# A gated cross-attention block on one core: in the feed-forward stage, batch 0 is narrowed in fp32, and work around it is placed anew

### Which function is being tuned?

```python
# x (4, 512, 256), ctx (4, 1601, 256), 16 heads of 16
x = x + tanh(g_xattn[0]) * xattn(layernorm(x), ctx, ctx, mask, Wq, bq, Wk, bk, Wv, bv, Wo, bo)
# the feed-forward stage; weights are alpha * sign(w), alpha = mean(|w|) of a row; gelu is exact
h = gelu(einsum('bsd,hd->bsh', layernorm(x), bw1) + b1)         # 256 -> 1024
x = x + tanh(g_ffn[0]) * (einsum('bsh,dh->bsd', h, bw2) + b2)   # 1024 -> 256
```

### What does the change do?

Batch 0's hidden activations are kept whole in fp32 (`h0`, laid over the space of `hT` buffer 0), and its narrowing multiplies them with an fp32 copy of the signs (`w2f`, made by one ScalarE copy): 32 fp32 matmuls of 128x256 in place of 96 bf16 ones. Its rounding, subtractions and middle parts are gone. TensorE's order becomes: transpositions(0), (1), widen(0), widen(1), project, narrow(0) tiles 0 and 1, transpositions(2), narrow(0) tiles 2 and 3, widen(2), narrow(1) tiles 0 and 1, transpositions(3), narrow(1) tiles 2 and 3, widen(3), narrow(2), narrow(3). VectorE's and ScalarE's orders follow it. GpSimd's additions of `b2` begin after the split of batch 1, and the last batch's normalisation moves from VectorE to GpSimd. The wait for the stores of heads and sums moves from GpSimd at the end of `attention` to the DMA queue's engine at the start of `finish`.

```diff
--- before
+++ after
@@ -316,7 +316,7 @@
         scored, exps, summed, out_kept = sem("scored"), sem("exps"), sem("summed"), sem("out_kept")
-        out_stored = [sem("out_stored0"), sem("out_stored1")]
+        out_stored = w["out_stored"]
         max_scored, max_taken, wait_carrier = sem("max_scored"), sem("max_taken"), sem("wait_carrier")
@@ -696,8 +696,6 @@
                         last.then_inc(xb_ready, 1)
-                for stored in out_stored:
-                    pool.wait_ge(stored, B * NG // 2 * 32)
@@ -1195,14 +1193,6 @@
-def layernorm_scales(nc, v, mean_var, rstd, var_ready, std_ready, step, base, index):
-    nc.vector.tensor_scalar(rstd[:, :, 0], mean_var[:, :, 1], LN_EPS, None, ALU.add).then_inc(var_ready, 1)
-    v.wait_ge(std_ready, index + 1)
-    nc.vector.reciprocal(rstd[:, :, 1], rstd[:, :, 0]).then_inc(step, 1)
-    v.wait_ge(step, base)
@@ -1227,6 +1217,9 @@
+        whole = hT[:, 0, :, :, :].rearrange("p a f s -> p (a f s)").bitcast(F32)
+        h0, w2f = whole[:, 0:FC * S].rearrange("p (f s) -> p f s", f=FC), whole[:, FC * S:FC * S + FC * D]
         ps_y = es.enter_context(nc.psum_tensor("ps_y", [P, 2, S], F32))
@@ -1234,6 +1227,7 @@
         scaled, projected, xb_ready, x1_ready = sem("scaled3"), sem("projected"), sem("xb_ready3"), sem("x1_ready3")
+        rstd_ready, w2_ready = sem("rstd_ready"), sem("w2_ready")
         ln_step, var_ready, std_ready, xn_ready = sem("ln_step3"), sem("var_ready3"), sem("std_ready3"), sem("xn_ready3")
@@ -1244,6 +1238,8 @@
             def _(sp):
+                for stored in w["out_stored"]:
+                    sp.wait_ge(stored, B * NG // 2 * 32)
                 sp.dma_start(sums[:, :], sums_d[LAST, :, :].rearrange("h s -> (h s)").rearrange("(p c) -> p c", p=P)).then_inc(sums_in, 16)
@@ -1269,14 +1265,22 @@
-                add_b2(0)
                 pool.wait_ge(x_in, 16)
...
                 last.then_inc(xb_ready, 1)
-                for b in range(1, B):
+                pool.wait_ge(h_lo, FC)
+                for b in range(LAST):
                     add_b2(b)
-                for b in range(B):
+                pool.wait_ge(rstd_ready, 1)
+                for t in range(QT):
+                    nc.gpsimd.tensor_scalar(xn_last[:, t, :], x1_last[:, t, :], mean_var[:, t, 0:1], rstd[:, t, 1:2],
+                                            ALU.subtract, ALU.mult).then_inc(xn_ready, 1)
+                add_b2(LAST)
+                store(0)
+                store(1)
+                for b in range(2, B):
                     store(b)
@@ -1296,31 +1300,38 @@
-                def round_mid(n):
-                    b, f = n // FC, n % FC
+                def round_mid(b, f):
+                    n = (b - 1) * FC + f
                     act.wait_ge(h_rest, n + 1)
...
-                split_xT(0)
-                for b in range(B):
-                    if b + 1 < B:
-                        split_xT(b + 1)
+                def gelu(b):
                     if b >= 2:
...
                     for f in range(FC):
-                        n = b * FC + f
-                        act.wait_ge(hidden, n + 1)
+                        n = (b - 1) * FC + f
+                        act.wait_ge(hidden, b * FC + f + 1)
                         if n >= RING_H:
                             act.wait_ge(h_rest, n - RING_H + 1)
-                        nc.scalar.activation(h[:, f % RING_H, :], ps_h[:, f % RING_H, :], ACT.Gelu, bias=b1_s[:, f:f + 1],
+                        dst = h[:, f % RING_H, :] if b else h0[:, f, :]
+                        nc.scalar.activation(dst, ps_h[:, f % RING_H, :], ACT.Gelu, bias=b1_s[:, f:f + 1],
                                              scale=w["a1"][:, f:f + 1]).then_inc(gelu_ready, 1)
-                        if f:
-                            round_mid(n - 1)
-                    round_mid(b * FC + FC - 1)
-                    if b == 1:
-                        act.wait_ge(var_ready, 1)
-                        nc.scalar.activation(rstd[:, :, 0], rstd[:, :, 0], ACT.Sqrt).then_inc(std_ready, 1)
+                        if b and f:
+                            round_mid(b, f - 1)
+                    if b:
+                        round_mid(b, FC - 1)
+                split_xT(0)
+                split_xT(1)
+                gelu(0)
+                nc.scalar.activation(w2f, w["w2T"].rearrange("p f d -> p (f d)"), ACT.Copy).then_inc(w2_ready, 1)
+                gelu(1)
+                act.wait_ge(var_ready, 1)
+                nc.scalar.activation(rstd[:, :, 0], rstd[:, :, 0], ACT.Sqrt).then_inc(std_ready, 1)
+                for b in range(2, B):
+                    split_xT(b)
+                    gelu(b)
@@ -1343,10 +1354,7 @@
                     v.wait_ge(ln_step, 2 * QT)
-                    layernorm_scales(nc, v, mean_var, rstd, var_ready, std_ready, ln_step, 2 * QT + 1, 0)
-                    for t in range(QT):
-                        nc.vector.tensor_scalar(xn_last[:, t, :], x1_last[:, t, :], mean_var[:, t, 0:1], rstd[:, t, 1:2],
-                                                ALU.subtract, ALU.mult).then_inc(xn_ready, 1)
+                    nc.vector.tensor_scalar(rstd[:, :, 0], mean_var[:, :, 1], LN_EPS, None, ALU.add).then_inc(var_ready, 1)
@@ -1358,34 +1366,33 @@
-                def h_low(n):
-                    b, f = n // FC, n % FC
-                    v.wait_ge(h_mid, n + 1)
+                def h_low(b, f):
+                    v.wait_ge(h_mid, (b - 1) * FC + f + 1)
                     nc.vector.tensor_tensor(hT[:, b % 2, 2, f, :], hrest[:, f % RING_H, :], hT[:, b % 2, 1, f, :], ALU.subtract).then_inc(h_lo, 1)
...
                     for f in range(FC):
-                        n = b * FC + f
-                        v.wait_ge(gelu_ready, n + 1)
+                        n = (b - 1) * FC + f
+                        v.wait_ge(gelu_ready, b * FC + f + 1)
                         if f == 0 and b >= 2:
...
                         if f > 1:
-                            h_low(n - 2)
+                            h_low(b, f - 2)
                         if n >= RING_H:
...
                         nc.vector.tensor_tensor(hrest[:, f % RING_H, :], h[:, f % RING_H, :], hT[:, b % 2, 0, f, :], ALU.subtract).then_inc(h_rest, 1)
-                    h_low(b * FC + FC - 2)
-                    h_low(b * FC + FC - 1)
-                def add_up(b):
+                    h_low(b, FC - 2)
+                    h_low(b, FC - 1)
+                def add_up(b, tiles):
...
                         v.wait_ge(y_out[b % 2], b // 2 * 16)
-                    for t in range(QT):
+                    for t in tiles:
                         v.wait_ge(added, b * QT + t + 1)
@@ -1394,24 +1401,29 @@
                 nc.vector.reciprocal(recips[:, :], sums[:, :]).then_inc(recips_ready, 1)
-                for b in range(B):
-                    if b + 1 < B:
-                        split_xT(b + 1)
-                    if b == 1:
-                        scale_heads()
-                    split_h(b)
-                    if b == 1:
-                        layernorm()
-                    if b:
-                        add_up(b - 1)
-                add_up(B - 1)
+                split_xT(1)
+                scale_heads()
+                split_h(1)
+                layernorm()
+                add_up(0, (0, 1))
+                v.wait_ge(std_ready, 1)
+                nc.vector.reciprocal(rstd[:, :, 1], rstd[:, :, 0]).then_inc(rstd_ready, 1)
+                split_xT(2)
+                add_up(0, (2, 3))
+                split_h(2)
+                add_up(1, (0, 1))
+                split_xT(3)
+                add_up(1, (2, 3))
+                split_h(3)
+                add_up(2, range(QT))
+                add_up(3, range(QT))
...
                     pe.wait_ge(scaled, 1)
-                    pe.wait_ge(x_rest, 3 * DC)
+                    pe.wait_ge(x_rest, 2 * DC)
                     for t in range(QT):
@@ -1421,7 +1433,10 @@
                         pe.wait_ge(xn_ready, QT)
-                    if b:
+                    if b == 2:
+                        pe.wait_ge(x1_ready, QT)
+                    elif b:
                         pe.wait_ge(x_rest, b * DC)
@@ -1439,27 +1454,37 @@
-                def narrow(b):
-                    pe.wait_ge(h_lo, (b + 1) * FC)
-                    for t in range(QT):
+                def narrow(b, tiles):
+                    if b:
+                        pe.wait_ge(h_lo, b * FC)
+                    else:
+                        pe.wait_ge(gelu_ready, FC)
+                        pe.wait_ge(w2_ready, 1)
+                    for t in tiles:
                         if b * QT + t >= 2:
                         for f in range(FC):
+                            if b == 0:
+                                last = nc.tensor.matmul(ps_y[:, t % 2, 0:D], h0[:, f, t * P:(t + 1) * P], w2f[:, f * D:(f + 1) * D],
+                                                        start=f == 0, stop=f == FC - 1)
```

(20 more changed lines are left out.)

### Where does the old version spend its time?

One profiled execution on the slowest core, in us unless ns is written; L12 is line 12 of the kernel. 1 busy time (PEld: TensorE's weight loads), 2 busy tenths in 40 slices (PEclk: granted clock), 3 DMA queues, 4 the chain that ended last, 5 costly groups with the idle time before them and its releaser, 6 DMA issues. The chain is left out here.

```text
span 1018.7 us, 16080 instructions
## 1 busy us (share of the span) xinstructions
PE 871.4 (86%) x4883; PEld 363.1 (36%) x4960; DVE 716.6 (70%) x2488; ACT 565.9 (56%) x1044; POOL 275.1 (27%) x342
## 2 busy tenths in 40 slices
PE   4268489999995898999989999999888998868887
PEld 2125244343232343432324433322222333334556
DVE  1559288778884676878857776888688881369774
ACT  2200255666664556667645566766576767747440
POOL 9317134424100444141014343210000142060100
PEclk9569699999997999999989999999799999979999
DMA  7454932123814321238153110570701400020001
GB/s 244 121 145 86 166 112 75 48 63 91 133 25 97 116 81 48 61 75 143 32 114 115 33 41 7 109 138 2 184 5 50 150 15 12 1 75 1 21 22 42
DMA packets 50751, 78.97 MB, mean 78 GB/s; under 512 B 13245, under 2 KB 40001, under 8 KB 49217
## 3 DMA queue, kind: packets, MB, share of 16 engines
q1 hardware_dynamic: 45480, 67.37, 28.1%
q0 software_dynamic: 2528, 7.25, 2.1%
q10 hardware_dynamic: 2648, 3.20, 1.0%
HBM read 58.04 MB, written 19.55 MB: 76 GB/s over the span
## 5 line engine op out<-in xcount | busy, mean ns | idle before, releaser
L820 DVE CUSTOM_DVE_ANT_0 junk<-ps,bias 128x401 bf16<-128x401 f32 (+1 forms) x1024 | 535.0, 573 | 172.5 <-PE ps L1129 168.6
L782 ACT ACTIVATE probs<-ps 128x512 f32<-128x512 f32 (+1 forms) x832 | 446.2, 601 | 276.0 <-PE ps L1152 214.7
L1129 PE MATMUL ps<-kst,qst 112*128 112x401 bf16 (+1 forms) x1024 | 347.4, 345 | 42.6 <-DMA qst<-qparts_d 16.8
L1152 PE MATMUL ps<-qst,kst 128*128 128x512 bf16 (+1 forms) x759 | 289.9, 387 | 36.1 <-issue 13.5
L1169 PE MATMUL ps<-probs,vals 128*32 128x512 f32 (+1 forms) x1664 | 223.7, 610 | 3.0 <-ACT probs L782 3.0
L1129 PEld LDWEIGHTS ps<-kst,qst 112*128 112x128 bf16 x1024 | 100.5, 98 | 316.0 <-DVE cmax L820 231.8
L1152 PEld LDWEIGHTS ps<-qst,kst 128*128 128x128 bf16 (+1 forms) x832 | 83.5, 101 | 137.4 <-ACT probs L782 62.9
L820 DVE DVE_READ_ACCUMULATOR2_ANT cmax<- 128x1 f32 x1024 | 84.3, 82 | 0.0
L632 POOL TENSOR_SCALAR kp<-kf 128x512 bf16<-128x512 f32 (+1 forms) x31 | 41.2, 1328 | 144.6 <-ACT kf L746 123.4
L643 POOL DMA_DIRECT2D heads_d<-outs x16 | 9.9, 621 | 222.4 <-DVE outs L835 222.4
L1169 PEld LDWEIGHTS ps<-probs,vals 128*32 128x32 f32 (+1 forms) x1664 | 32.9, 108 | 63.5 <-issue 39.6
(11 more groups left out here) (148 smaller groups left out, 646.0 us busy)
## 6 DMA issues: line engine op xcount, KB each, us to landing
kst<-kparts_d SPq DMA_DIRECT2D x30, 400.2 KB
kparts_d<-kp SPq DMA_DIRECT2D x108, 64.0 KB
qst<-qparts_d SPq DMA_DIRECT2D x96, 64.0 KB
kst<-kparts_d SPq DMA_DIRECT2D x30, 200.1 KB
c_s<-in_ctx_dram SPq DMA_DIRECT2D x11, 512.0 KB, 4.1
m_s<-in_mask_BxSxS_ik_dram SPq DMA_DIRECT2D x12, 401.0 KB, 4.6
m_s<-in_mask_BxSxS_ik_dram SPq DMA_DIRECT2D x12, 399.5 KB, 4.7
heads_d<-outs POOLq DMA_DIRECT2D x16, 256.0 KB, 2.5
```

The lines of the kernel that those rows point to most:

```text
L782: nc.scalar.activation(probs[0:r, tile % PR, h, :], ps[0:r, BANK_S + n % RING_S, :], ACT.Exp, scale=SCALE).then_inc(exps, 1)
L820: nc.vector.tensor_tensor_reduce(junk[:, n % RING_C, 0:cn], ps[:, BANK_C + n % RING_C, 0:cn], bias[:, b % 2, qt, c0:c0 + cn], 1.0, LOWEST, ...
L1129: nc.tensor.matmul(ps[:, BANK_C + n % RING_C, 0:cn], qst[g][0:MAX_ROW, h, qt * P:(qt + 1) * P], kst[g][0:MAX_ROW, h, c0:c0 + cn], start=Tr ...
L1152: last = nc.tensor.matmul(ps[0:r, bank, :], kst[g][:, h, kt * P:kt * P + r], qst[g][:, h, :], start=True, stop=not mixed)
```

### What were the times without the change?

| | |
|---|---|
| measured, median of 3 (lowest to highest) | 1023.47 us (1023.32 to 1026.55) |
| the profiled execution's own time | 1020.54 us |
| its span in the profile | 1018.7 us |
| mean granted TensorE clock | 0.939 |
| TensorE matmul busy | 871.4 us (86%) |
| VectorE busy | 716.6 us (70%) |
| ScalarE busy | 565.9 us (56%) |
| GpSimd busy | 275.1 us (27%) |

### Faster or slower?

Faster: a run takes 1.4% less time than it did.

The changed kernel takes 1009.64 us (median of 4 runs, 1006.18 to 1011.68) against 1023.39 us (median of 4, 1020.21 to 1026.55). The ratio is 0.986, 95% interval 0.982 to 0.991. The profiled execution took 1007.83 us, with a span of 1005.9 us and a mean granted clock of 0.943.

What follows compares the result with a forecast made beforehand. TensorE alone was taken to bound the feed-forward stage: 93.7 us of work, 13.7 less than before, minus 1.5 us of waits, plus 1.5 us from an earlier start, gives 13.7 us gained: 1010.0 us, range 1006.5 to 1014.5.

Steps and rivals of the forecast that it cites:

- both holes: Feed-forward stage before the change: TensorE idles 4.3 us during batch 0's split and 4.9 us during the last batch's layernorm.
- TensorE alone would bound the stage: Feed-forward stage: every later split has a narrowing or widening beside it, leaving 93.7 us of TensorE work.
- batch 0's split leaving VectorE: Start of the feed-forward stage: without that split on VectorE, widen(1) follows widen(0) at once; before, TensorE idled 4.3 us.
- 1.5 us of waits: Feed-forward stage: 1.5 us set against the gain, as GpSimd's twelve additions slow VectorE in the layernorm and `add_up(0)`.
- the late `y_step`: Feed-forward stage: `y_step` may come late, counted within the 1.5 us of short waits.
- TensorE's work: Feed-forward stage: widenings, three bf16 narrowings, project, batch 0's fp32 products and two later transpositions, 93.7 us, 13.7 less than before.
- The 32 fp32 products: Batch 0's narrowing: at 0.45 us each they cost 14.5 us, about 3.9 more than the split form.
- The first two widenings: Start of the feed-forward stage: 10.9 us for the first widening and 10.3 for the next.
- The late transpositions: Feed-forward stage: two later transpositions at about 1.0 us each, an estimate from 1.94 us at the slow start.
- The moved wait: Between attention and feed-forward: moving the wait for the stores starts the stage 1.5 us earlier; most of the gap stays.
- small holes: Batches 2 and 3 before the change: smaller holes, with matmuls right behind a hole at a granted clock near 0.78.
- The other side: Feed-forward stage: unbroken TensorE work granted only 0.78, 94 us become 120, kernel about 1035 us; slower given 0.03.

### Why was the prediction right, and where its account was off?

**The result.** The prediction was 1010.0 us with a gain of 13.7 us in the feed-forward stage and its start; 1009.64 us was measured, and the trace shows 13.42 us there. Below, widen(b) and narrow(b) are the widening and the narrowing of batch b, and the stage runs from TensorE's first transposition to the end of the last narrowing.

**The main cause.** TensorE no longer waits for VectorE between the first widening and widen(2): that stretch went from 55.95 to 45.78 us after the stage's first transposition, 10.2 of the 13.4 us. Before, TensorE stood idle 4.2 us in the middle of the second widening (the split of batch 0 and that of batch 2's input stood in VectorE's queue) and 4.9 us ahead of the third tile of the first narrowing (the last batch's layernorm and normalisation stood ahead of `add_up`). After, neither hole is there. VectorE's timeline shows why for the second one. Before, from the layernorm's start over the normalisation to the first `add_up` operation:

```profile
942.55 1.65 DVE L1337 SCALAR_TENSOR_TENSOR x<-ps_xt,gate,x 128x256 f32<-128x256 f32 x4
...
946.88 1.38 DVE L1348 TENSOR_SCALAR xn<-x,mean_var,rstd 128x256 f32<-128x256 f32 x4
948.17 0.42 DVE L1390 TENSOR_TENSOR y<-ps_y,a2row 128x256 f32<-128x256 f32 x1
```

and after:

```profile
933.07 1.65 DVE L1348 SCALAR_TENSOR_TENSOR x<-ps_xt,gate,x 128x256 f32<-128x256 f32 x4
...
936.64 0.41 DVE L1397 TENSOR_TENSOR y<-ps_y,a2row 128x256 f32<-128x256 f32 x1
```

The layernorm starts 33.7 instead of 42.1 us after the first transposition, and `add_up` follows its start by 3.57 instead of 5.62 us. The 9.1 us of holes are not the whole account of the 10.2. The matmuls behind the two holes had run at a granted clock of 0.78 and took some 2.8 us longer than at 1.00, and that is gone too; the fp32 narrowing costs some 3.3 us more than the split one; and 1.0 us is not gained but moved, since the transpositions of batch 3 now stand behind widen(2). The prediction named both holes and said that TensorE alone would bound the stage, and it does: 95.6 us from first widening to last narrowing, with 2.04 us idle (1.76 + 0.28).

**Which part earned it.** The prediction began with batch 0's split leaving VectorE, and had the second widening follow the first at once because of it. The new order with the late additions is the main cause and nearly suffices alone: with it, and batch 0 split as before, the stretch to widen(2) was 46.3 us, 9.65 of the 10.17 us gained. The difference of 0.5 us to the changed kernel is less than the 0.9 us by which two traces of the same instructions differed there. With the fp32 form alone in the old order the stretch was 50.5 us. The two parts overlap: once TensorE has no holes, a further microsecond off VectorE is worth nothing there. How much of the new order's value hangs on a detail, the kernel with split and new order but early additions on GpSimd shows: 51.15 us, so with the split on VectorE the late additions are worth 4.85 us, and with the fp32 form they are worth nothing (45.6 early, 45.78 late). In the old order with the split, late additions alone gave 0.5 us in one run, less than that scatter. In the new order the fp32 form and the late additions buy the same time twice.

**GpSimd's additions.** The prediction charged 1.5 us of waits, because GpSimd's additions would slow the layernorm and `add_up(0)`, and because `y_step` might come late. The size was near (2.04 us idle) and the late `y_step` was right, but the place of the slowing was wrong: the layernorm's eight first operations took what they took before, beside the additions, and the delay came one batch later. GpSimd's twelve additions (9.53 us) and its normalisation (5.01 us) pushed its last four additions (3.40 us) onto the start of batch 2's split. There a VectorE cast took 0.86 instead of 0.43 us, and in the run with the same instructions but the wait put back one took 2.22 us. With the additions of batches 0 to 2 early, the last four ended ahead of the split, the cast took 0.43 us and the hole fell from 1.76 to 0.78 us. The Trainium skill, "GPSIMD Engine Reference", section "1. Specifications", says that GpSimd shares its SBUF interfaces with VectorE, in contention with instructions in a two-port mode or with two SBUF inputs. The traces agree as to two inputs: an addition of two SBUF tiles took up to 0.58 instead of 0.43 us beside GpSimd, while the multiplication that reads PSUM kept its 0.41 to 0.42 us in the same stretch. The cast has one input in SBUF and was slowed all the same; in which mode it ran, no trace here shows.

**The terms of the sum.** TensorE's work was put at 93.7 us and was 93.6 (95.6 less 2.04), but three terms missed in ways that nearly cancelled, which is luck. The 32 fp32 products took 2 x 6.91 = 13.8 us, not 14.5: the price came from 8 products in 3.62 us, which hold the time of the last one's end, and in a longer run one costs 0.43 us. The first two widenings took 21.9 us together (904.93 to 926.80), not 10.9 + 10.3 = 21.2, because TensorE's clock rose later at their start: 0.55 over the first 3.07 us, where the kernel before had 0.80 over 3.01 us. The late transpositions within the first narrowing cost 0.87 us, not 1.0.

**The moved wait.** The wait for the stores, moved from GpSimd at the end of the attention part to the DMA queue's engine, was predicted at 1.5 us and measured at 1.66 us: with that wait alone put back, the time from the last store's issue to the first transposition was 5.38 us again, from 3.72. The rest of the gap is not that wait.

**The second half.** The prediction spoke of small holes and a clock near 0.78 behind them, and counted all narrowings at full speed afterwards. The hole inside the second narrowing went from 2.53 to 1.76 us, but only because the transpositions of batch 3 now fill 1.04 us of it: from the start of the narrowing to its third tile it was 7.93 us before and is 8.04 us after. So the whole gain behind widen(2) is that the 48 matmuls behind the hole took 5.40 instead of 7.08 us. That 1.68 us is not safely the change's: with only the additions moved, one run of the kernel before had the same hole of 2.53 us and took 5.41 us behind it, and the changed kernel with the wait put back took 7.07 us. So some 11.7 of the 13.4 us are the change's, with nearly 1 us of scatter between traces, and 1.7 us may be chance; that the time came within 0.4 us of the forecast is in part luck.

**The other side.** The prediction's way to a slower kernel was that unbroken work would be granted only 0.78. It did not happen: behind the first 3 us of the first widening everything was granted 1.00, to the end of the last narrowing.

### What carries over to other kernels?

When two engines take turns, write down each one's queue ahead of the point where the other waits, and move what is not needed by that point behind it. That gave most here (9.65 of 10.2 us), at no cost in arithmetic. Cutting work from the waiting side's supplier is worth only what reordering has left; test the parts alone, since gains that close the same hole don't add. In these traces GpSimd's operations cost least beside a stretch where VectorE is idle or reads PSUM, and that stretch moves when VectorE's work changes.

### What did the runs show of the hardware?

The same hole did not always cost the same clock. Behind a hole of TensorE in the second narrowing, 48 matmuls took 5.40 us (holes of 0.78, 1.58 and 1.76 us), 5.41 (2.53, twice), 7.08 (2.53), 7.07 (2.29) and 7.07 us (2.91). By stretches (busy time of TensorE, its weight loads, VectorE, ScalarE and GpSimd, then the granted clock), in the kernel with batch 0 split in the new order:

```profile
962.69:965.59 2.90, 0.00 (x0) 0.03 (x1) 2.77 (x6) 1.76 (x4) 0.00 (x0) 1.00 0.00 0
965.59:972.50 6.91, 6.91 (x49) 5.54 (x50) 4.41 (x9) 1.23 (x2) 0.00 (x0) 0.75 0.00 0
```

and with the fp32 form alone in the old order:

```profile
966.85:969.38 2.53, 0.00 (x1) 0.00 (x0) 2.40 (x6) 0.63 (x1) 0.00 (x0) 1.00 0.00 0
969.38:974.70 5.32, 5.32 (x49) 4.78 (x50) 2.01 (x5) 0.00 (x0) 0.00 (x0) 1.00 0.02 3
```

The hole of 2.29 us was followed by a mean of 0.75 (7.07 us), the longer one of 2.53 us by 1.00. The Trainium skill, "TensorE: Matmul & The Clock Gate", section "What's actually happening", says that the clock has two levels, 1.2 and 2.4 GHz, and is set by how busy the engine has been. A mean of 0.75 fits a stretch that was partly at either level; the hole's length alone did not decide it in these runs. So behind holes of 2.3 to 2.9 us the same 48 matmuls differed by some 1.7 us from trace to trace.
